# Issuing the next stack's load ahead of the wait for the maxima rows, in the second half of each self unit

## The chip, the cores and the metric

The kernel runs on one core of one Trainium2 chip. The metric is device time in microseconds. Before the change it is 513.12 us, the median of three runs (512.17 to 513.48).

## The reference

One decoder layer on x (8 batches, 256 tokens, width 128, float32) in three stages, each added to x: causal self attention with LoRA projections, windowed cross attention to ctx_1024, and an attention in which each token attends either to the tokens of class "pos" or to the others. All have 16 heads of dimension 8.

```python
x = x + self_attn(layernorm(x))            # causal; q, k, v, out = lora_linear
x = x + cross_attn(layernorm(x), ctx, ctx) # |i - j| <= 64, with biases
x = x + class_attn(layernorm(x))           # softmax over same-class keys
scores = einsum('bhqd,bhkd->bhqk', q, k) / sqrt(8)
attn   = softmax(where(mask, scores, -inf)) ; ctx = attn @ v ; out = ctx @ Wo
```

## The kernel before

**Units and halves.** A unit is one batch in one stage: 8 self units (0 to 7), 8 cross units (8 to 15), two idle ones, 8 class units. Each unit has 16 heads, worked in two halves of 8. Halves are numbered g = 2 * unit + h. Every engine runs the same loop over slots g, each slot cut into eight places p = 0 to 7, with tasks put at fixed places by the table `PLACES` (line 72) and `bench_tasks` (line 98).

**Precise scores from bfloat16.** q and k are float32. A unit's q and k (task `qk`, lines 664 to 681) are split into three bfloat16 parts each (ScalarE parts 1 and 2, VectorE part 3) and six products of parts are summed. For this the parts are stored to the scratch tensor `part_scr` in DRAM (`store_parts`, lines 469 to 478: six DMAs, 768 KB for a unit) and loaded back, rearranged, as a *stack*: for each head, 48 rows (8 dimensions x 6 terms) over the 256 positions, in `stk`. `stacks(g)` (lines 429 to 444) loads the 8 heads of half g in one DMA of 384 KB. `stk` has two buffers, so `stacks(g)` waits until the scores of half g-4 are done, and for the unit's part stores.

**Two passes.** The first pass (`first_pass`, lines 556 to 600) computes scores from rows 0 to 95 of the stack into `ps_a`; VectorE takes each row's negated maximum (`take_max`, line 926) into `nm`. When the 8 heads are done, the maxima are split into three bfloat16 parts, transposed by TensorE (task `max_rows`, line 645), copied by ScalarE to `mt` (line 800), stored by the sync engine to `max_scr` and loaded from there into rows 96 to 98 of the stack (`max_rows`, lines 455 to 467: one store of 12 KB, a wait till it has landed, two loads of 6 KB). The second pass (`second_pass`, lines 541 to 554) multiplies 99 rows, so the maximum is subtracted by the matmul, into `ps_b`; ScalarE exponentiates (line 862), GpSimd masks (line 1126 in self units), and `values_pass` (line 618) multiplies with the values.

**Who works on what in slot g.** TensorE, at place p: second pass of head p of half g; the chunks of the first pass of half g+2 that fall on p; in place 0 or so the second values pass of half g-1; then the tasks. A self half has six first-pass chunks, none at place 0 and the first at place 1; a cross half has eight, one at each place. The task `max_rows` for half g+1 comes at place 1 of an even self slot and at place 0 of an odd one. `qk` for unit n+2 comes at place 3 of an even slot, its parts at place 5.

**The sync engine** runs the same slots, in program order and without places. In slot g it loads one batch of ctx (g = 0 to 7) and weights (g = 2, 4, 5), then calls `max_rows(g+1)`, then `stacks(g+3)`, and in even slots then `store_parts(n+2)`. `max_rows(g+1)` begins with a wait until ScalarE has copied the transposed maxima. All these DMAs go through one queue, q1. What slot g brings in is used in slot g+1: the maxima rows by the second pass of half g+1 (line 546), the stack by the first pass of half g+3 (line 564).

Of the kernel before, what the change touches and what calls it, by code (L numbers as in the profile page):

```python
# [12 lines left out]
SELF, CROSS, CLASS, IDLE = "self", "cross", "class", "idle"  # L13
# [11 lines left out]
def layer_kernel(nc: bass.Bass, x, ctx_1024, L0_attn_wq, L0_attn_aq, L0_attn_bq, L0_attn_wk, L0_attn_ak,  # L25
# [32 lines left out]
    def kind(u):  # L58
        return UNITS[u][0] if 0 <= u < NU else IDLE

    def live(u):
        return kind(u) != IDLE
# [127 lines left out]
    def turn(task, u):  # L190
        return bench_order[(task, u)]
# [36 lines left out]
    with ExitStack() as ctx:  # L228
# [152 lines left out]
        def stack_sem(g):  # L381

            return stack_ready[g % 4]
# [31 lines left out]
        def _(sp):  # L415
            def rows(v):
                return v.rearrange("(a n) -> a n", a=1)
# [11 lines left out]
            def stacks(g):  # L429
                u, h0, buf = g // 2, HH * (g % 2), (g // 2) % 2  # L430

                sp.wait_ge(parts_stored, NSTORE * (part_order[u] + 1))
                if g - 4 >= 0 and live((g - 4) // 2):
                    sp.wait_ge(scores, HH * (half_no[g - 4] + 1))
                if g == 0:
                    sp.wait_ge(stack0_zero, 2)
                elif g < 4:
                    sp.wait_ge(stacks_zero, g)
                if g - 4 >= 0 and kind((g - 4) // 2) == CLASS:

                    sp.wait_ge(filled, turn("reg_scores", g - 4) + 1)
                sp.dma_start(stk[0:CLS, buf, h0:h0 + HH],
                             part_scr[u].rearrange("t (d h) s q -> (t d) h s q", d=HD)[:, h0:h0 + HH]
                             ).then_inc(stack_sem(g), 16)

            def class_rows(g):
                u, h0, buf = g // 2, HH * (g % 2), (g // 2) % 2
                wait_cleared(sp, "turn_class", 0)
                bb = UNITS[u][1]
                for s in range(2):  # L450
                    at = 2 * (B * s + bb)
                    c = cls_t[at:at + 2, :].unsqueeze(1).broadcast_to([2, HH, S])
                    sp.dma_start(stk[CLS:CLS + 2, buf, h0:h0 + HH, s, :], c).then_inc(stack_sem(g), 16)

            def max_rows(g):
                u, h0, buf = g // 2, HH * (g % 2), (g // 2) % 2
                wait_cleared(sp, "max_rows", g)
                n = maxima(g)
                sp.dma_start(max_scr[g, 0:3 * n], mt[0:3 * n, g % 2, :]).then_inc(max_stored, 16)
                sp.wait_ge(max_stored, max_store_count(g))  # L460
                m = max_scr[g, 0:3 * n].rearrange("(k m) q -> k m q", k=3)
                for t in range(NT):
                    sp.dma_start(stk[MROW:MROW + 3, buf, h0:h0 + HH, 0, P * t:P * (t + 1)],  # L463
                                 m[:, HH * t:HH * (t + 1)]).then_inc(max_ready[g % 2], 16)
                if kind(u) == CLASS:
                    c = m[:, NT * HH:].rearrange("k a c -> k (a c)").rearrange("k (h r) -> k h r", h=HH)
                    sp.dma_start(qx[MROW:MROW + 3, buf, h0:h0 + HH, :], c).then_inc(max_ready[g % 2], 16)

            def store_parts(u):
                for a, ready in enumerate((part1_ready, part2_ready, parts_ready)):  # L470
                    sp.wait_ge(ready, part_order[u] + 1)
                    for s in range(2):

                        at = [t for t in range(NTERM) if TERMS[t][s] == a]
                        step = at[1] - at[0] if len(at) > 1 else 1
                        dst = part_scr[u, at[0]:at[-1] + 1:step, :, s, :].rearrange("t r q -> r t q")
                        src = parts[:, a, s, :].unsqueeze(1).broadcast_to([P, len(at), S])
                        sp.dma_start(dst, src).then_inc(parts_stored, 16)

            def finish(b):  # L480
                wait_cleared(sp, "project", CLASS0 + b)
                sp.dma_start(out[b].rearrange("(t p) d -> p t d", p=P), xr[:, b]).then_inc(stored, 16)

            for g in SLOTS:
                n, h = g // 2, g % 2

                if 0 <= g < B:
                    sp.dma_start(ct[:, g], ctx_1024[g].rearrange("(t p) d -> p t d", p=P)).then_inc(ctx_in, 16)
                if g == 2:
                    for i, a in enumerate((L0_xattn_Wq, L0_xattn_Wk, L0_xattn_Wv, L0_xattn_Wo)):  # L490
                        sp.dma_start(w[:, 1, i, :], a).then_inc(w_in, 16)
                    sp.dma_start(w[:, 2, 0:3, :], L0_ffn_W_qkv.rearrange("i (a o) -> i a o", a=3)).then_inc(w_in, 16)
                    sp.dma_start(w[:, 2, 3, :], L0_ffn_W_proj).then_inc(w_in, 16)
                if g == 4:
                    for i, a in enumerate((L0_xattn_bq, L0_xattn_bk)):
                        sp.dma_start(qk_row[0:1, i, :], rows(a)).then_inc(small_in, 16)
                    sp.dma_start(v_col[:, :], L0_xattn_bv.rearrange("(d a) -> d a", a=1)).then_inc(small_in, 16)
                    for dst, a in ((o_bias[:, 0, :], rows(L0_xattn_bo)),
                                   (o_bias[:, 1, :], rows(L0_ffn_b_proj)),
                                   (g_row[:, :], L0_ffn_g_info[0, 0:1, :])):  # L500
                        sp.dma_start(dst, a.broadcast_to([P, D])).then_inc(small_in, 16)
                if g == -1:
                    stacks(2)
                if g == 5:
                    sp.wait_ge(qx_made, 2)
                    for k in range(2):
                        sp.dma_start(qx[CLS + k:CLS + k + 1], qx_cls[0:1, k]).then_inc(small_in, 16)
                if live((g + 1) // 2):
                    max_rows(g + 1)
                if 0 <= g + 3 and g + 3 != 2 and live((g + 3) // 2) and kind((g + 3) // 2) != CLASS:  # L510
                    stacks(g + 3)
                if n == CLASS0 - 2 and h == 1:

                    stacks(2 * CLASS0)
                    stacks(2 * CLASS0 + 1)
                    class_rows(2 * CLASS0)
                    class_rows(2 * CLASS0 + 1)
                elif kind((g + 3) // 2) == CLASS and g + 3 > 2 * CLASS0 + 1:
                    stacks(g + 3)
                    class_rows(g + 3)  # L520
                if h == 0 and kind(n + 2) in (SELF, CROSS):
                    store_parts(n + 2)
                if h == 1 and kind(n - 1) == CROSS:
                    store_parts(n - 1 + B + 2)
                if h == 1 and kind(n - 1) == CLASS:
                    finish(UNITS[n - 1][1])
# [749 lines left out]
```

## Time and profile before

| | |
|---|---|
| three timed runs | 512.17, 513.12, 513.48 us |
| profiled execution, its own time | 509.08 us |
| its span, first to last instruction | 507.3 us |
| mean granted TensorE clock | 0.945 of full |
| busy: TensorE, VectorE, ScalarE, GpSimd | 434.1, 355.5, 290.7, 164.5 us |
| packets on q1, share of 16 engines' span | 36.5% |

The times of single rows are microseconds from the start of the profiled span, so sums made from them compare with the profiled execution, not directly with the median of the three runs. In the names of engines PE is TensorE's matmul side, DVE VectorE, ACT ScalarE, POOL GpSimd, and SPq the sync engine's queue of DMA issues; L442 is line 442 of the kernel. A row of an SPq issue gives the time that the issue itself took, not the transfer.

### The profile page before, as it was taken

The numbers are of one execution on the slowest core, as the hardware profiler recorded it, in microseconds if no ns is written. First come the engines' busy times: TensorE is split into PE (matmuls) and PEld (weight loads), VectorE is DVE, ScalarE is ACT, GpSimd is POOL, SyncE is SP. The second block draws the span as 40 slices with busy tenths as digits, with TensorE's granted clock in tenths as the row PEclk, the third lists the DMA queues.
The fourth block names the chain that finished last, engine by engine and source line by source line (L and its number), as shares of the span: only waits on it lengthen the run. The fifth ranks groups of instructions, "written<-read, shape, count | busy, mean of one in ns | idle before, by whom it ended". The sixth has DMA issues, their size and how long they took to land.

```text
span 507.3 us, 13456 instructions
## 1 busy us (share of the span) xinstructions
PE 434.1 (86%) x4914; PEld 295.2 (58%) x4928; DVE 355.5 (70%) x870; ACT 290.7 (57%) x667; POOL 164.5 (32%) x310
## 2 busy tenths in 40 slices
PE   4478988898998998899999997536799999999996
PEld 3246665666665666676676664322466767666753
DVE  4276677777777786888888873546567878877732
ACT  2216665667575666676676657320356757666773
POOL 3912235633333263565565465310000000001000
PEclk9998999999999999999999999655579999999999
DMA  4454746552444243455455411502311322223100
GB/s 109 109 120 119 171 91 130 115 120 54 112 116 107 50 116 87 109 128 148 109 128 147 110 48 53 125 0 67 70 36 38 78 49 63 56 61 68 45 18 13
DMA packets 57861, 44.32 MB, mean 87 GB/s; under 512 B 10194, under 2 KB 55492, under 8 KB 55492
## 3 DMA queue, kind: packets, MB, share of 16 engines
q1 hardware_dynamic: 57268, 43.24, 36.5%
q8 instruction: 40, 0.66, 0.6%
q10 hardware_dynamic: 528, 0.22, 0.2%
q14 instruction: 25, 0.20, 0.2%
HBM read 22.64 MB, written 20.54 MB: 85 GB/s over the span
## 4 chain that ended last, share of the span: by engine, by line
PE 46%; DMA 20%; DVE 12%; issue 8%; ACT 5%; POOL 5%; SPq 4%; POOLq 0%; ACTq 0%; DVEq 0%
DMA stk<-part_scr 10%; PE ps_v L618 9%; PE ps_a L572 9%; PE ps_b L551 8%; DMA stk<-cls_t 5%; DMA max_scr<-mt 4%; DVE nm L926 4%; PE bench L705 2%; PE bench L680 2%; PE ps_a L586 2%; PE bench L681 2%; POOL pr L1132 2%; PE bench L645 1%; PE bench L715 1%; SPq L463 1%
## 5 line engine op out<-in xcount | busy, mean ns | idle before, releaser
L926 DVE TENSOR_REDUCE nm<-ps_a 128x2 f32<-128x512 f32 (+2 forms) x368 | 222.3, 638 | 65.3 <-PE ps_a L572 63.9
L862 ACT ACTIVATE pr<-ps_b 128x384 f32<-128x384 f32 (+1 forms) x384 | 196.6, 529 | 73.4 <-PE ps_b L551 70.5
L572 PE MATMUL ps_a<-stk 96*128 96x256 bf16 (+2 forms) x768 | 134.7, 267 | 13.3 <-DMA stk<-cls_t 8.2
L551 PE MATMUL ps_b<-stk 99*128 99x256 bf16 (+2 forms) x768 | 136.1, 261 | 6.6 <-ACT pr L862 4.5
L618 PE MATMUL ps_v<-pr,vv 128*32 128x256 f32 (+2 forms) x1536 | 90.2, 353 | 4.0 <-POOL pr L1132 2.0
L572 PEld LDWEIGHTS ps_a<-stk 96*128 96x128 bf16 x768 | 73.6, 102 | 33.7 <-DMA stk<-cls_t 11.4
L551 PEld LDWEIGHTS ps_b<-stk 99*128 99x128 bf16 x768 | 63.4, 99 | 32.6 <-ACT pr L862 12.6
L1132 POOL TENSOR_SCALAR_AFFINE_SELECT pr<-pr 128x256 f32<-128x256 f32 (+1 forms) x128 | 63.8, 530 | 43.0 <-ACT pr L862 43.0
L1126 POOL TENSOR_SCALAR_AFFINE_SELECT pr<-pr 128x1024 f32<-128x1024 f32 x32 | 35.3, 1105 | 79.2 <-ACT pr L862 79.2
L618 PEld LDWEIGHTS ps_v<-pr,vv 128*32 128x32 f32 x1536 | 41.6, 110 | 32.5 <-issue 10.5
L586 PE MATMUL ps_a<-mask_w,identb 128*128 128x384 bf16 x128 | 42.0, 328 | 9.6 <-DMA stk<-part_scr 7.9
L375 POOL TENSOR_TENSOR nm<-nm 128x18 f32<-128x18 f32 x16 | 3.5, 217 | 122.9 <-DVE nm L926 122.9
L800 ACT ACTIVATE mt<-bench 48x128 bf16<-48x128 bf16 (+1 forms) x48 | 12.9, 270 | 42.8 <-PE bench L645 42.5
L868 ACT ACTIVATE ot<-ps_v 128x512 f32<-128x512 f32 x48 | 28.7, 597 | 8.5 <-PE ps_v L618 8.5
L705 PE MATMUL bench<-ident,ot 128*128 128x128 f32 x192 | 30.5, 282 | 1.5 <-ACT ot L868 1.5
L1148 POOL TENSOR_TENSOR rs<-ve,neg_half 128x2 f32<-128x2 f32 x24 | 16.9, 706 | 33.0 <-DVE ve L951 24.6
L705 PEld LDWEIGHTS bench<-ident,ot 128*128 128x128 f32 x192 | 21.1, 142 | 9.3 <-issue 5.5
L978 DVE TENSOR_TENSOR rest<-bench,parts 128x512 f32<-128x512 f32 x16 | 11.0, 688 | 19.8 <-ACT parts L824 19.8
L834 ACT ACTIVATE vv<-bench 128x256 f32<-128x256 f32 x24 | 9.2, 384 | 27.0 <-PE bench L697 26.5
L1035 DVE TENSOR_TENSOR parts<-rest,parts 128x512 bf16<-128x512 f32 x24 | 16.5, 686 | 6.3 <-ACT parts L854 6.2
L1003 DVE RECIPROCAL rec<-bench 128x16 f32<-128x16 f32 x48 | 12.0, 250 | 12.6 <-PE bench L705 12.1
L586 PEld LDWEIGHTS ps_a<-mask_w,identb 128*128 128x128 bf16 x128 | 12.3, 96 | 13.7 <-DMA stk<-part_scr 10.3
(148 smaller groups left out, 505.0 us busy)
## 6 DMA issues: line engine op xcount, KB each, us to landing
stk<-part_scr SPq DMA_DIRECT2D x48, 384.0 KB
part_scr<-parts SPq DMA_DIRECT2D x48, 192.0 KB, 3.0
part_scr<-parts SPq DMA_DIRECT2D x48, 128.0 KB, 2.2
part_scr<-parts SPq DMA_DIRECT2D x48, 64.0 KB, 2.0
stk<-max_scr SPq DMA_DIRECT2D x96, 6.0 KB
ct<-in_ctx_dram SPq DMA_DIRECT2D x8, 128.0 KB, 3.8
out_dram<-xr SPq DMA_DIRECT2D x8, 128.0 KB, 3.7
xr<-in_x_dram SPq DMA_DIRECT2D x1, 768.0 KB, 5.3
```

The source lines that it names most:

```text
L551: last = pe.matmul(ps_b[:, i % 2, at:at + b - a], stk[0:KB, buf, h, 1, t * P:(t + 1) * P], stk[0:KB, buf, h, 0, a:b], start=True, stop=True)
L572: return pe.matmul(dst, stk[0:KA, buf, h, 0, t * P:(t + 1) * P], stk[0:KA, buf, h, 1, a:b], start=start, stop=True, skip_group_check=True)
L586: pe.matmul(bank[:, 0:2 * WW], identb[:, :], mask_w[:, :, :].rearrange("p a b -> p (a b)"), start=True, stop=False, skip_group_check=True)
L618: last = pe.matmul(ps_v[32 * j:32 * j + 32, quad, a:b], vv[:, buf, t, h, :], pr[:, (i + j) % RING, at:at + b - a], start=(t == 0), stop=Tr ...
L705: last = pe.transpose(bench[:, GV * i:GV * (i + 1)], ot[:, g % 2, q, P * t:P * (t + 1)], ident[:, :])
L862: act.activation(pr[:, i % RING, 0:wd], ps_b[:, i % 2, 0:wd], ACT.Exp, scale=SCALE).then_inc(exp_done, 1)
L868: act.activation(ot[:, g % 2, :, :], ps_v[:, :, :], ACT.Copy).then_inc(ot_ready, 1)
L926: dve.tensor_reduce(dst, src, AX.X, ALU.max, negate=True).then_inc(max_taken, 1)
L1035: dve.tensor_tensor(parts[:, 2, :, :], rest[:, :, :], parts[:, 1, :, :], ALU.subtract).then_inc(parts_ready, 1)
L1126: pool.affine_select(out=both, in_=both, compare_op=ALU.is_ge, fill=0.0, base=0, pattern=[[0, 4], [0, 2], [1, P]], channel_multiplier=-1). ...
L1132: last = pool.affine_select(out=v, in_=v, compare_op=ALU.is_ge, fill=0.0, base=base, pattern=[[0, 4], [s, m]], channel_multiplier=-s)
L1148: pool.tensor_tensor(rs[:, :], ve[:, :], neg_half[:, 0:NT], ALU.pow).then_inc(rstd_ready, 1)
```

## The change

In slots g = 3, 5, ..., 15 (second half of a self unit, not the first unit) `stacks(g + 3)` is called ahead of `max_rows(g + 1)`. In all other slots the order stays. No instruction is added or taken away, and no other engine's program changes.

```diff
+                stack_first = kind(n) == SELF and h == 1 and g > 1
+                if stack_first:
+                    stacks(g + 3)
                 if live((g + 1) // 2):
                     max_rows(g + 1)
-                if 0 <= g + 3 and g + 3 != 2 and live((g + 3) // 2) and kind((g + 3) // 2) != CLASS:
+                if 0 <= g + 3 and g + 3 != 2 and live((g + 3) // 2) and kind((g + 3) // 2) != CLASS and not stack_first:
                     stacks(g + 3)
```

## Rows read from the trace of the kernel before

**Rows 1.** The page's part 1: busy us, share of the span, instructions.

```profile
PE 434.1 (86%) x4914; PEld 295.2 (58%) x4928; DVE 355.5 (70%) x870; ACT 290.7 (57%) x667; POOL 164.5 (32%) x310
```

**Rows 2.** The page's part 4, the chain that ended last, shares by line.

```profile
DMA stk<-part_scr 10%; PE ps_v L618 9%; PE ps_a L572 9%; PE ps_b L551 8%; DMA stk<-cls_t 5%; DMA max_scr<-mt 4%; DVE nm L926 4%; PE bench L705 2%; PE bench L680 2%; PE ps_a L586 2%; PE bench L681 2%; POOL pr L1132 2%; PE bench L645 1%; PE bench L715 1%; SPq L463 1%
```

**Rows 3.** The chain in order of time, 114 to 122 us: start, us, what.

```profile
114.32 2.12 DMA max_scr<-mt
...
116.46 0.27 SPq L463
...
117.15 4.49 DMA stk<-part_scr
121.64 0.27 issue
```

**Rows 4.** Waits, 62 to 175 us: waiter <- releaser: total us, times, longest.

```profile
PE ps_a L572 <- DMA stk<-part_scr: 3.7, 4, 1.4
...
PE ps_b L551 <- ACT pr L862: 2.3, 7, 0.3
...
PE ps_a L586 <- DMA stk<-part_scr: 1.9, 2, 1.0
```

**Rows 5.** Windows: us, busy PE, PEld, DVE, ACT, POOL, clock, DMA share, GB/s.

```profile
112.00:128.50 16.50, 14.99 (x174) 10.54 (x166) 12.12 (x31) 10.88 (x25) 5.10 (x6) 1.00 0.42 101
```

**Rows 6.** Waits of the sync queue, whole span.

```profile
SPq L442 <- DMA part_scr<-parts: 6.7, 4, 4.7
```

**Rows 7.** Timeline of the sync queue, single issues: start, us, what.

```profile
61.06 0.45 SPq L478 DMA_DIRECT2D part_scr<-parts  x1
...
66.72 0.41 SPq L488 DMA_DIRECT2D ct<-in_ctx_dram  x1
...
112.14 0.44 SPq L478 DMA_DIRECT2D part_scr<-parts  x1
...
128.69 0.57 SPq L478 DMA_DIRECT2D part_scr<-parts  x1
...
133.11 0.32 SPq L442 DMA_DIRECT2D stk<-part_scr  x1
...
163.77 0.45 SPq L478 DMA_DIRECT2D part_scr<-parts  x1
```

**Rows 8.** Issue to landing, for 61.06, 66.72, 112.14, and 128.69 alike 163.77.

```profile
part_scr<-parts SPq DMA_DIRECT2D x1, 64.0 KB, 3.2
...
ct<-in_ctx_dram SPq DMA_DIRECT2D x1, 128.0 KB, 4.4
...
part_scr<-parts SPq DMA_DIRECT2D x1, 64.0 KB, 2.6
...
part_scr<-parts SPq DMA_DIRECT2D x1, 64.0 KB, 3.6
```

**Rows 9.** The chain in order of time, stack loads of slots 3 and 15.

```profile
66.34 4.45 DMA stk<-part_scr
...
168.66 4.53 DMA stk<-part_scr
```

**Rows 10.** The chain in order of time, 34 to 38 us: the maxima loads.

```profile
34.87 0.30 SPq L463
...
35.22 1.48 DMA stk<-max_scr
```

**Rows 11.** Timeline of TensorE, start of slot 10; in brackets the idle time before.

```profile
119.70 0.33 PE L551 MATMUL ps_b<-stk 99*128 99x256 bf16 x2
...
121.91 0.28 PE L572 MATMUL ps_a<-stk 96*128 96x128 bf16 x2 [0.83 <-DMA stk<-part_scr]
```

**Rows 12.** Timeline of TensorE, start of slot 16.

```profile
171.88 0.33 PE L551 MATMUL ps_b<-stk 99*128 99x192 bf16 x2
173.23 0.34 PE L586 MATMUL ps_a<-mask_w,identb 128*128 128x384 bf16 x1 [1.02 <-DMA stk<-part_scr]
```

**Rows 13.** Windows, a stretch at half clock; columns as in rows 5.

```profile
321.80:340.00 18.20, 8.34 (x38) 4.84 (x30) 8.86 (x31) 3.95 (x8) 1.57 (x3) 0.50 0.29 59
```

## The prediction

> I call a *half* one slot g of the main loop, as the code does. In slot g TensorE runs the second pass (scores for the exponentials) of half g and the first pass (scores for the row maxima) of half g+2. So the stack that the sync engine loads in slot g, stacks(g+3), and the maxima rows that it stores and loads there, max_rows(g+1), are both first used in slot g+1: the maxima rows by its first instruction, the second pass of head 0, the stack a little later, by the first chunk of the first pass. This pair of deadlines decides the case.
>
> **What bounds the kernel now.** I read the busy shares first [rows 1]: TensorE is busy 86% of the span, no other engine over 70%. Then the chain that ended last [rows 2]: a tenth of it is the load of stacks and 4% the store of maxima rows, so some transfers are on the path although the DMA queues have room. Then the chain in order of time around one boundary, slot 9 to 10 [rows 3]: maxima store issued at 114.32, landed 2.12 later at 116.44, the first of the two small loads issued at 116.46, the stack load issued at 117.15 and landed 4.49 later at 121.64, TensorE going on 0.27 behind that, at 121.91. The waits of TensorE in the stretch of the seven changed slots (g = 3, 5, ..., 15) confirm it [rows 4]: 3.7 us in four waits in front of a self first pass and 1.9 us in two in front of a cross one, 5.6 us in six waits; the seventh boundary (137.7) has none. That is all that an earlier stack can give back by itself: 5.6 us or 1.1%. A pair of slots (112.0 to 128.5) holds 15.0 us of TensorE work in 16.5 us [rows 5], so what is stalled at a boundary isn't made up for inside the pair.
>
> **What the change moves.** No instruction is added or removed. In seven slots the order on the sync queue becomes: stack load (one DMA of 384 KB), then maxima store (12 KB), wait for it, two maxima loads. Two queues are passed: the sequencer's own order, and the order of the DMA rings behind it, since all of these go out through the same queue q1.
>
> *When can the stack load go?* It waits for the scores of half g-1, which are done before slot g begins, and for the six part stores of unit n+2. Now that second wait costs almost nothing (6.7 us in four waits in the whole kernel, [rows 6]), because the engine has stood in the maxima wait before. Moved ahead it becomes the real one. In slot 9 the last part store is issued at 112.14 and lands 2.6 later [rows 7, 8], at 114.74: that is the new issue time, against 117.15 [rows 3], so the load goes out 2.4 us earlier. For slot 3: 61.06 + 3.2 = 64.26 against 66.34, 2.1 earlier. For slot 11: 128.69 + 3.6 = 132.29 against 133.11, 0.8 earlier. For slot 15: 163.77 + 3.6 = 167.37 against 168.66, 1.3 earlier [rows 7 to 9].
>
> *When do the maxima rows come?* Their store can be issued only after the stack load, and its packets stand behind 384 KB in the same rings. The trace has the same situation with another small transfer: in slot 3 the sync engine issues a stack load at 66.34, which lands 4.45 later at 70.79 [rows 9], and 0.38 us behind it a 128 KB load of ct, which takes 4.4 us, to 71.1 [rows 7, 8]: it lands with the stack, not before it. So I let the store land with the stack load, 4.5 us after its issue [rows 3, 9], where it now needs 2.12 [rows 3]. Bounds: 0.4 later, as the ct load; or 0.5 earlier, as 12 KB of data are done sooner. Then the two maxima loads: the first issued at 34.87, the second landed at 35.22 + 1.48 = 36.70 [rows 10], 1.83 us in all; 0.02 more for the sync engine's step from landing to issue [rows 3]. I take 1.9.
>
> *One boundary worked out, slot 9 to 10.* Stack load out at 114.74, landed 119.23, maxima rows usable at 121.13. TensorE wants them at 119.70, its first second-pass matmul of slot 10 [rows 11]. New stall: 1.4 us. The stack is there by then, so the old stall of 0.83 [rows 11] goes. From the first second-pass matmul to the first pass it takes 121.91 - 119.70 - 0.83 = 1.38 us of work, so the first pass now starts at 122.51 instead of 121.91: 0.6 us later.
>
> *The same for all.* Written in general, the new first pass starts at P + D + 1.9 + 1.38, the old one at S + D + 0.27 (the 0.27 is the row behind the landing, [rows 3]), with P the landing of the last part store, S the old issue of the stack load, D its duration, which drops out. A self boundary gets later by 3.0 - (S - P): you pay 3.0 us for the maxima rows' trip and get back how much sooner the stack leaves. For slot 3 that is 3.0 - 2.1 = +0.9, slot 9 +0.6, slot 11 +2.2. The last two (g = 13, 15) lead into a cross slot, where the first chunk comes at once: 173.23 - 171.88 - 1.02 = 0.33 us of work [rows 12] and some 0.05 behind the landing (168.66 + 4.53 = 173.19, [rows 9]), so 2.2 - (S - P); slot 15: 2.2 - 1.3 = +0.9. Mean of the four worked out: 1.15; times seven boundaries, 8.0 us. The delays add up, since everything that P of the next pair hangs on (the qk task, the parts, the part stores) comes behind the stalled point in TensorE's order.
>
> *What is covered.* A stall lets ScalarE catch up; TensorE's waits for its exponentials between 62 and 175 us are 2.3 us in seven waits [rows 4], and I let 0.3 us of them go, with the rest as a lower bound. Issue time on the sync engine, 0.3 us for the moved DMA [rows 7], is hidden: it stands in waits anyway. The even slots, the cross and class halves keep their order. Sum: 8.0 - 0.3 = about +8 us (bounds from the terms: +3, with the store landing 0.5 earlier seven times and half of ScalarE's waits gone; +12, with 0.4 later each time and slots as bad as slot 11).
>
> A rule of the Trainium skill would turn this around. The chain shows 4.5 us for a 384 KB stack load [rows 3, 9]. "DMA: Bandwidth & Descriptors", section "Anatomy of one DMA — SWDGE (gpsimd) path", fits a DMA as about 2.0 us plus bytes over 436 GB/s; for 393,216 bytes I estimate 2.9 us from it. With that, the maxima rows of slot 10 would be usable at about 119.5, before TensorE wants them, and the change would be a gain of the old stalls. The trace disagrees with its 4.49.
>
> **The rivals.**
> 1. *The maxima store isn't held up by the stack load* (other side, faster). The point from which it decides: the store lands within about 3 us of the stack's issue. Then it goes out 0.4 behind the stack, takes its old 2.1 and the loads 1.9: in slot 9 114.74 + 4.4 = 119.1, before 119.70, and the old stalls go: -5.6 us, less a little for slots where P is late, -5. Time 508. For it: data of 12 KB alone need 1.4 to 2.1 us. Against it: the ct load in the same position [rows 8].
> 2. *The stalls swap evenly* (no change): later maxima rows cost what the earlier stack gives, because a stalled TensorE finds ScalarE and VectorE further ahead; VectorE has 12.1 and ScalarE 10.9 us of work in a pair of 16.5 [rows 5]. That would need about 1.1 us per boundary hidden, against 0.3 that I find. Time 513 to 514.
> 3. *The clock falls.* At each boundary TensorE will stand idle 1.4 to 2.9 us, at most 1.0 to 1.4 now in this stage. Its granted clock is full here and 0.50 between 321.8 and 340, where TensorE is busy 8.3 of 18.2 us [rows 13]. If the new gaps brought such a stretch into the self stage, TensorE's 15 us of each pair could at most double: over 525, near 550. Against it: gaps of 1.4 us leave the clock full today, and the share stays high. The Trainium skill's "TensorE: Matmul & The Clock Gate", section "HAM oscillation — how this bites in real kernels", tells of just this, DMA waits between bursts that take the clock down each time; no row here shows it for gaps this short.
> 4. *The change does nothing*, as the stack load's own wait holds it till the old time: P would have to be at or behind S; the four pairs show 0.8 to 2.4 us between them, so it would show as a loss anyway.
>
> **How the numbers follow.** The sum is made against the profiled execution: 509.1 us (span 507.3 and 1.8 around it), so 517 there. The three timed runs lie higher (median 513.12), and since nothing in the sum depends on that offset, I predict 513.1 + 8 = 521. About 0.3%, 1.5 us, is what a measurement can tell from no change. Chances: the forecast (slower by 3 to 12 us) 0.77; rival 1, 0.07; rival 2 with rival 4, 0.07; rival 3, 0.05; slower but outside my bounds for other reasons 0.04. Hence faster 0.07, same 0.07, slower 0.86. The range that holds eight in ten takes the main case, widened a little at the foot for rival 2: 515 to 526.
>
> **What would show it.** In the profile of the changed kernel: at the seven boundaries TensorE's second pass waits 1.4 to 2.9 us for the load of maxima rows, and the waits for the stack vanish in the even slots from 4 to 16; on the sync queue the stack's wait for part stores grows by several us; the maxima store takes about 4 to 5 us from issue in these slots instead of 1.4 to 2.4; self pairs last 17 to 18.5 us instead of 16.5; cross and class stages as before. I am wrong if the maxima store lands well before the stack, if the second pass doesn't wait, or if the pairs keep their length in spite of the waits.

## The result, and the profile after

The changed kernel takes 520.28 us (median of four runs, 516.79 to 521.49) against 512.64 for the kernel before in the same runs. The ratio is 1.0137 with a 95% interval of 1.0083 to 1.0191: 7.0 us slower, between 4.3 and 9.8 (the ratio is that of the mean times; the medians lie 7.6 us apart). The profiled execution took 521.49 us; its span is 519.7 us against 507.3, so the two profiles differ by 12.4 us. The profiled execution of before lies 3.6 us under its median, that of after 1.2 above its own. The profiles show where the time is; its size is the timed one.

Read as [rows 2], the page's part 4 of the changed kernel:

```profile
DMA max_scr<-mt 9%; PE ps_b L554 8%; PE ps_v L621 8%; PE ps_a L575 8%; DMA stk<-part_scr 6%; DMA stk<-cls_t 4%; DVE nm L929 4%; DMA part_scr<-parts 4%; SPq L478 3%; DMA stk<-max_scr 2%; PE bench L683 2%; PE bench L708 2%; PE ps_a L589 2%; PE bench L684 2%; POOL pr L1135 2%
```

The stack load fell from 10% to 6% of the chain; the maxima store rose from 4% to 9%, and the part stores (4%) and the maxima loads (2%) are new in this list. (TensorE's second pass, L551 before, is L554 now; other lines below the edit moved by 3.) The waits between 62 and 185 us, which answer to [rows 4]:

```profile
PE ps_b L554 <- DMA stk<-max_scr: 12.3, 7, 2.8
...
PE ps_b L554 <- ACT pr L865: 2.3, 7, 0.3
```

The 5.6 us of waits for the stack are gone from this stretch; 12.3 us in seven waits for the maxima rows stand in their place, one for each moved load. Here is the boundary from slot 9 to 10 in the chain in order of time, to be laid beside [rows 3]:

```profile
123.59 4.12 DMA max_scr<-mt
...
127.72 0.25 SPq L463
...
128.01 1.56 DMA stk<-max_scr
...
129.61 0.34 PE ps_b L554 x2
```

and what the sync queue issued for it, as in [rows 7]:

```profile
118.46 3.32 SPq L478 DMA_DIRECT2D part_scr<-parts  x6
123.16 0.33 SPq L442 DMA_DIRECT2D stk<-part_scr  x1
123.59 0.37 SPq L459 DMA_DIRECT2D max_scr<-mt  x1
127.72 0.58 SPq L463 DMA_DIRECT2D stk<-max_scr  x2
```

The store of 12 KB takes 4.12 us where it took 2.12. From the stack's issue at 123.16 to TensorE's second pass at 129.61 it is 6.45 us. The seven boundaries in TensorE's timeline, idle time before them in brackets:

```profile
71.82 0.50 PE L554 MATMUL ps_b<-stk 99*128 99x256 bf16 x2 [2.17 <-DMA stk<-max_scr]
91.50 0.34 PE L554 MATMUL ps_b<-stk 99*128 99x256 bf16 x2 [2.40 <-DMA stk<-max_scr]
111.73 0.34 PE L554 MATMUL ps_b<-stk 99*128 99x256 bf16 x2 [2.82 <-DMA stk<-max_scr]
129.61 0.34 PE L554 MATMUL ps_b<-stk 99*128 99x256 bf16 x2 [0.49 <-DMA stk<-max_scr]
147.85 0.34 PE L554 MATMUL ps_b<-stk 99*128 99x256 bf16 x2 [2.34 <-DMA stk<-max_scr]
165.72 0.34 PE L554 MATMUL ps_b<-stk 99*128 99x256 bf16 x2 [0.42 <-DMA stk<-max_scr]
184.85 0.34 PE L554 MATMUL ps_b<-stk 99*128 99x192 bf16 x2 [1.71 <-DMA stk<-max_scr]
```

From one to the next it is 17.9 to 20.2 us. Last the windows from the second pass of half 2 to that of half 18, columns as in [rows 5], first before:

```profile
52.34:189.92 137.58, 123.90 (x1339) 87.18 (x1348) 102.30 (x254) 88.64 (x207) 54.51 (x78) 1.00 0.47 107
```

and after, with three short pieces out of it:

```profile
71.60:74.90 3.30, 2.86 (x24) 1.48 (x25) 0.00 (x0) 0.98 (x2) 0.00 (x0) 0.50 0.29 76
92.10:95.40 3.30, 3.08 (x28) 1.71 (x22) 0.69 (x1) 1.35 (x4) 3.14 (x3) 0.50 0.00 0
112.60:115.90 3.30, 3.08 (x28) 1.92 (x20) 0.69 (x1) 1.25 (x3) 0.00 (x0) 0.50 0.02 4
...
52.79:201.71 148.92, 128.60 (x1338) 89.31 (x1348) 101.56 (x254) 89.41 (x207) 54.42 (x78) 0.97 0.43 99
```

The stretch of the seven slots is 11.3 us longer (148.92 against 137.58), nearly all of the difference between the spans. At the first three of the seven stalls (2.17, 2.40 and 2.82 us) TensorE's granted clock fell to its lower level, 0.50, for a short while; at the 2.34 us in front of 147.85 it stayed at full. The same matmuls were busy 4.7 us longer (128.60 against 123.90), and in the same stretch its waits for transfers grew by 7.1 us (13.3 against 6.2); less 1.2 us for GpSimd that it no longer waits, that is near the 11.3. So two things had to be told apart: the order of the transfers, and the clock.

### The profile page after: what moved, and what is told of

It reads as the page before. It is cut to its first block, busy times and chain, and to the rows that moved or that the text cites. A ratio compares the mean times of both kernels' runs of the same rounds, so it can differ in the third digit from the quotient of the medians.

```text
span 519.7 us, 13456 instructions
## 1 busy us (share of the span) xinstructions
PE 439.4 (85%) x4914; PEld 298.9 (58%) x4928; DVE 354.7 (68%) x870; ACT 290.9 (56%) x667; POOL 164.3 (32%) x310
## 4 chain that ended last, share of the span: by engine, by line
PE 43%; DMA 26%; DVE 10%; issue 7%; SPq 6%; ACT 5%; POOL 2%; ACTq 0%; POOLq 0%; DVEq 0%
DMA max_scr<-mt 9%; PE ps_b L554 8%; PE ps_v L621 8%; PE ps_a L575 8%; DMA stk<-part_scr 6%; DMA stk<-cls_t 4%; DVE nm L929 4%; DMA part_scr<-parts 4%; SPq L478 3%; DMA stk<-max_scr 2%; PE bench L683 2%; PE bench L708 2%; PE ps_a L589 2%; PE bench L684 2%; POOL pr L1135 2%
## 5 line engine op out<-in xcount | busy, mean ns | idle before, releaser
L554 PE MATMUL ps_b<-stk 99*128 99x256 bf16 (+2 forms) x768 | 138.0, 264 | 20.0 <-DMA stk<-max_scr 14.6
L621 PE MATMUL ps_v<-pr,vv 128*32 128x256 f32 (+2 forms) x1536 | 92.4, 360 | 2.5 <-POOL pr L1135 1.8
L575 PEld LDWEIGHTS ps_a<-stk 96*128 96x128 bf16 x768 | 74.7, 103 | 33.1 <-DMA stk<-cls_t 9.9
L554 PEld LDWEIGHTS ps_b<-stk 99*128 99x128 bf16 x768 | 63.3, 100 | 48.4 <-DMA stk<-max_scr 16.1
L1204 POOL TENSOR_TENSOR xr<-xr,o_bias 128x128 f32<-128x128 f32 x32 | 13.9, 456 | 22.0 <-DVE xn L962 16.2
```

The source lines that it names most:

```text
L554: last = pe.matmul(ps_b[:, i % 2, at:at + b - a], stk[0:KB, buf, h, 1, t * P:(t + 1) * P], stk[0:KB, buf, h, 0, a:b], start=True, stop=True)
L575: return pe.matmul(dst, stk[0:KA, buf, h, 0, t * P:(t + 1) * P], stk[0:KA, buf, h, 1, a:b], start=start, stop=True, skip_group_check=True)
L621: last = pe.matmul(ps_v[32 * j:32 * j + 32, quad, a:b], vv[:, buf, t, h, :], pr[:, (i + j) % RING, at:at + b - a], start=(t == 0), stop=Tr ...
```

## The experiments

I call the first theory *transfer order* (in the expectations it is "ring-order theory"): the maxima store lands only with the 384 KB stack load that goes ahead of it. Rivals: the sync engine's wait for the part stores is what costs; the clock is. A ratio is to the kernel before in the same runs. Three dots in a cut of code mark lines left out.

**Store ahead of the stack.** `max_rows` takes the stack as an argument and issues it between its store and its wait, in the seven slots:

```diff
                 sp.dma_start(max_scr[g, 0:3 * n], mt[0:3 * n, g % 2, :]).then_inc(max_stored, 16)
+                if between is not None:
+                    stacks(between)
                 sp.wait_ge(max_stored, max_store_count(g))
...
-                if stack_first:
-                    stacks(g + 3)
                 if live((g + 1) // 2):
-                    max_rows(g + 1)
+                    max_rows(g + 1, g + 3 if stack_first else None)
```

> In the seven changed slots the order on the sync queue is maxima store, stack load, wait for the store, maxima loads. Ring-order theory: the store goes ahead of the 384 KB and lands in 1.4 to 2.2 us as before; the stack leaves at the landing of the part stores instead of 0.8 to 2.4 us later; the two maxima loads stand behind the stack and land with it, 4.4 to 4.8 us after its issue plus 0.2. At slot 10 that is 114.8 + 4.6 = 119.4, before TensorE's 119.7. So the stalls of 2.2 to 2.8 us for the maxima rows shrink to under 0.5 us, most of the old 5.6 us of stack waits go too: 3 to 5 us faster than the kernel before (508 to 510). Rival (the loss comes from the sync engine standing in the wait for the part stores): the maxima loads are still issued only after that wait, so they stay late and the time stays above 516.

Measured: 507.10 us, ratio 0.9912 (0.9876 to 0.9947), 4.5 us faster than before. The boundary from slot 9 to 10 in its chain:

```profile
116.00 2.28 DMA max_scr<-mt
...
118.29 0.25 SPq L465
...
118.58 3.25 DMA stk<-max_scr
...
121.88 0.34 PE ps_b L554 x2
```

The store is back at 2.28 us with the stack load issued 0.42 us behind it. Now the 6 KB maxima loads are behind the stack, and they take 3.25 us instead of 1.5: the delay has moved to them. But the trip now begins at the store, ahead of the wait for the part stores, and the rows come sooner: TensorE's waits for them from the second pass of half 2 to that of half 18 are 3.0 us in four waits instead of 12.3 in seven. The rival with the wait for the part stores falls in its simple form: that wait still stands ahead of the maxima loads.

**A quarter of the stack.** The changed kernel, with 2 of 8 heads loaded in the seven slots. It leaves out the loads of the other six heads, so its result is not the layer's; only its times are read:

```diff
-                sp.dma_start(stk[0:CLS, buf, h0:h0 + HH],
+                hh = 2 if g in (6, 8, 10, 12, 14, 16, 18) else HH
+                sp.dma_start(stk[0:CLS, buf, h0:h0 + hh],
...
```

> The changed kernel, but in the seven slots the stack load brings only 2 of 8 heads (96 KB instead of 384 KB), so part of the scores of those halves is computed from old data. Ring-order theory: the maxima store lands with the smaller load, about 2.8 to 3.3 us after the stack's issue instead of 4.4 to 4.9, the stall in front of the second pass falls from 2.2 to 2.8 us to 0.5 to 1.3 us, and the time falls by 7 to 10 us to about 511 to 514. Rival (the wait for the part stores is what costs, or the store is slow beside any load): store 4.1 us as in the changed kernel, time 519 to 522.

Measured: 503.96 us in one execution, lower than expected. Slot 3 in its chain:

```profile
60.37 3.77 DMA part_scr<-parts
...
64.16 0.33 SPq L443
...
64.53 2.04 DMA max_scr<-mt
```

The same order and the same wait for the part stores, and the store takes 2.04 us instead of 4.22: what it waits for is the bulk ahead of it. That the kernel is faster even than the one before is no surprise, as the stack is smaller and lands sooner too, but no run takes that apart.

**Only the wait.** The order of before, with the wait for the part stores put ahead of `max_rows` in the seven slots:

```diff
+                if kind(n) == SELF and h == 1 and g > 1:
+                    sp.wait_ge(parts_stored, NSTORE * (part_order[(g + 3) // 2] + 1))
                 if live((g + 1) // 2):
                     max_rows(g + 1)
```

> The kernel before, with its order kept (maxima store, wait, loads, then stack), but in the seven slots the sync engine first waits for the unit's part stores, as the moved stack load now makes it do. Ring-order theory: the store still lands 1.4 to 2.3 us after its issue, the maxima rows stay 0 to 1 us ahead of TensorE, so the second pass waits little (under 2 us in all against 12.3); but the stack load goes out later by the time between ScalarE's copy and the landing of the part stores, 0.5 to 1.4 us at each boundary (6.4 us over seven), and the first pass waits for it. So a loss of 3 to 6 us against the kernel before, in the waits for the stack and not in those for the maxima rows. Rival (the wait for the part stores is the whole of the changed kernel's loss): 7 to 8 us slower, with the second pass waiting for the maxima rows.

Measured: 519.31 us, ratio 1.0126 (1.0079 to 1.0174), 6.5 us slower, more than I expected and as much as the changed kernel. Its waits:

```profile
PE ps_a L574 <- DMA stk<-part_scr: 7.0, 6, 1.8
PE ps_a L588 <- DMA stk<-part_scr: 3.1, 2, 1.9
```

TensorE doesn't wait for the maxima rows in this stretch; it waits 10.1 us for the stack, where it waited 6.2 in the same stretch of the kernel before. So the loss is as large as the changed kernel's, but it is another loss: the wait ahead of everything makes the whole trip (store, loads, stack) start at the landing of the part stores. A part of it is the clock, which fell twice in this profile (142.0 to 145.0 and 179.5 to 182.5, 0.50): TensorE was busy 126.74 us in the stretch against 123.90. The changed kernel's trip starts at that landing too, but with the stack first. Each of the two costs about 7 us against the order before, in which the store, when it is ready, does not stand behind that wait.

The changed kernel's own trace shows this hold too. ScalarE's copy to `mt`, which makes the store ready, and the store's issue, in slots 3 and 13:

```profile
63.82 0.27 ACT L803 ACTIVATE mt<-bench 48x128 bf16<-48x128 bf16 x1 [0.46 <-PE bench L648]
...
65.82 0.91 SPq L459 DMA_DIRECT2D max_scr<-mt  x1
...
159.47 0.27 ACT L803 ACTIVATE mt<-bench 48x128 bf16<-48x128 bf16 x1 [0.46 <-PE bench L648]
...
159.76 0.44 SPq L459 DMA_DIRECT2D max_scr<-mt  x1
```

In slot 3 the store was ready 1.7 us before it could go, in slot 13 it went at once. Over the seven slots the five in which it was held back, by 0.9 to 2.0 us, are the five with stalls of 1.7 to 2.8 us; the two in which it was not (9 and 13) have the stalls of 0.49 and 0.42. So the loss has two parts, the hold behind the wait and the slow landing behind the bulk. Each is shown by a run (this one, and the quarter stack); their shares in the 7 us were not measured.

**The store through ScalarE's queue**, twice. First issued by ScalarE right behind its copy to `mt`, with the sync engine's own store left out in these slots:

```diff
+                    if g in (4, 6, 8, 10, 12, 14, 16):
+                        wait_cleared(act, task, g)
+                        act.dma_start(max_scr[g, 0:n], mt[0:n, g % 2, :]).then_inc(max_stored, 16)
```

> The changed kernel, but the maxima store of the seven halves is issued by ScalarE on its own queue right behind its copy to mt; the sync engine issues the stack load, waits for the store, issues the loads. Ring-order theory (order within the queue of the sync engine): the store goes out at the old time, up to 1 us before the stack, and lands in 2 to 3 us; the maxima loads go out behind the stack and land with it; stall under 0.5 us; 2 to 5 us faster than the kernel before, less some 0.5 us of issue time on ScalarE per store: 508 to 513. Rival (the DMA engines themselves are what the store waits for, whatever the queue): the store lands with the stack again, 4 us, and the time stays at 518 to 521.

Measured: 510.02 us, ratio 0.9986 (0.9950 to 1.0023). The stalls went (1.4 us in two waits), the loss too, but there is no clear gain against the kernel before. It doesn't tell queue from engines, since the store left ahead of the stack in nearly every slot. So a second version, in which ScalarE also waits for the part stores and does one tiny activation first:

```diff
                         wait_cleared(act, task, g)
+                        act.wait_ge(parts_stored, NSTORE * (part_order[(g + 2) // 2] + 1))
+                        act.activation(warm[:, :], ident[0:1, 0:1], ACT.Exp)
```

> The maxima store on ScalarE's own queue again, but ScalarE too waits for the part stores and does one tiny activation first, so that the store goes out just behind the stack load, with its 384 KB in flight, as in the changed kernel, only through another queue. If order within the one queue is what held the store up, it now lands 1.4 to 2.5 us after its issue, ahead of the stack. If the 16 DMA engines are what it waits for, whatever the queue, it lands with the stack again, 3.9 to 4.6 us after its issue. The time says little (ScalarE stands still up to 1.4 us at each of seven boundaries): 510 to 520.

Measured: 518.53 us in one execution. Its timeline at slot 3, and the chain there:

```profile
64.47 0.33 SPq L442 DMA_DIRECT2D stk<-part_scr  x1
...
64.55 0.33 ACTq L809 DMA_DIRECT2D max_scr<-mt  x1
```

```profile
64.55 4.47 DMA max_scr<-mt
```

Issued 0.08 us behind the stack load, on another engine's queue, the store still takes 4.47 us. A second queue doesn't help. The packets show where it waits: q1 is the sync engine's queue, q10 here ScalarE's (packets, MB, share of the 16 DMA engines), first from 65.5 to 66.8 us, then from 66.8 to 68.3:

```profile
q1 hardware_dynamic: 40, 0.33, 103.6%
...
q1 hardware_dynamic: 20, 0.03, 15.8%
q10 hardware_dynamic: 64, 0.01, 10.8%
```

(A packet counts whole where it starts, hence 103.6%.) In the first of these stretches 40 packets of the load start on the 16 engines and none of the store; its 64 packets come among the load's last ones. So the 12 KB stand behind the 384 KB although their queue is another, and the idea that order within one queue alone holds the store up fell. By what rule the engines keep that order the packets don't show.

**Filling the stall.** Eight matmuls of 128x512 into a score bank that is overwritten, issued ahead of the wait for the maxima rows in the changed kernel's seven halves (the wait for ScalarE's exponentials moves ahead of them too):

```diff
+                if c == 0 and g in (4, 6, 8, 10, 12, 14, 16):
+                    for _ in range(8):
+                        pe.matmul(ps_b[:, i % 2, :], identb[:, :], mask_c[:, :, :].rearrange("p a b -> p (a b)"),
+                                  start=True, stop=True)
...
```

> The changed kernel with eight matmuls of 128x512 into a score bank that is overwritten at once, issued in the stall in front of the second pass of the seven halves (some 1.7 us at full clock). Clock theory: the three stretches at half clock in the self stage (from 71.5, 92.0 and 112.5 us in the profile) go, and the time falls by about 2 to 3 us, to 517 to 518. Rival (the low stretches cost nothing, as TensorE isn't what bounds there): time the same within 1 us, or up to 1 us more where the fill outlasts the stall.

Measured: 522.23 us, ratio 1.0215 (1.0141 to 1.0289); no gain. In its profile the pieces behind the first stalls are at full clock, and so is the whole stretch, from the second pass of half 2 to that of half 18 (last line):

```profile
70.00:74.00 4.00, 3.00 (x39) 1.98 (x39) 0.90 (x2) 1.74 (x4) 0.00 (x0) 1.00 0.25 64
90.00:94.00 4.00, 3.36 (x40) 2.16 (x40) 1.29 (x2) 2.12 (x6) 3.76 (x4) 1.00 0.14 37
107.00:111.00 4.00, 4.00 (x42) 2.31 (x41) 1.23 (x4) 1.74 (x4) 0.00 (x0) 1.00 0.01 3
...
51.48:199.70 148.22, 136.18 (x1392) 92.45 (x1404) 101.54 (x254) 89.41 (x207) 54.41 (x78) 1.00 0.42 98
```

The stretch lasts 148.22 us with the clock at full, and 148.92 in the changed kernel, where it fell three times; before it was 137.58. So the clock is not what the change costs. The maxima rows came as late as in the changed kernel; at three of the seven boundaries the fill ended last, by up to about 0.5 us, which is a cost of the fill. The interval leaves no room for the gain of 2 to 3 us that I expected.

**One boundary alone.** The changed order in slot 11 only, first in one execution, then timed, then timed with the fill in that one stall:

```diff
-                stack_first = kind(n) == SELF and h == 1 and g > 1
+                stack_first = g in (11,)
```

> The changed order in slot 11 alone. By the prediction's sum this boundary costs most: no wait for the stack stood there before (nothing to give back), and the maxima rows come some 2.4 us after TensorE wants them; the six other boundaries keep their waits for the stack. From the second pass of half 10 to that of half 12 the profile should show 18 to 18.7 us instead of 16.5, the other pairs as in the kernel before. A boundary that costs under 1 us would say that the loss comes from the repetition (each stall making the next pair's part stores late), not from the single boundary.

> The kernel with the changed order in slot 11 alone once more, now timed. Its first look showed the pair at 19.1 us, the maxima rows 2.6 us late, and behind it a stretch of 10.2 us at half clock in which the next pair took 21.3 us instead of 17.4. Ring-order theory alone: one boundary of +2 to 2.6 us, so 0.4 to 0.5% slower (515 to 516 where the kernel before has 513). If the fall of the clock behind the stall is the rule, about 5 us slower (0.9 to 1.1%), and the profile shows a half-clock stretch from 135 to 140 us again.

> The same with eight matmuls of 128x512 into a score bank that is overwritten at once, issued in the stall in front of the second pass of half 12 alone. The maxima rows are late as before. Clock theory: no half-clock stretch behind this boundary, next pair 17 to 18 us, and 2 to 3 us less than the run before it if that one shows the stretch in most of its executions. Rival (the clock costs nothing): the same time as the run before it, within its interval.

Measured: 517.45 us in the one execution; 517.07 timed, ratio 1.0069 (1.0034 to 1.0104), 3.5 us; with the fill 518.01, ratio 1.0108 (1.0061 to 1.0155). The pair of slots that ends with the moved boundary, and the pair behind it, as windows: the one execution,

```profile
120.60:139.72 19.12, 15.16 (x167) 10.53 (x166) 13.08 (x35) 11.25 (x26) 5.19 (x6) 0.98 0.38 86
139.72:161.06 21.34, 20.08 (x172) 14.26 (x175) 11.62 (x28) 11.38 (x27) 5.86 (x7) 0.78 0.32 77
```

and the timed kernel's profile:

```profile
121.45:140.12 18.67, 15.44 (x169) 10.53 (x166) 13.08 (x35) 11.25 (x26) 5.19 (x6) 1.00 0.39 88
140.12:157.40 17.28, 16.27 (x174) 11.65 (x175) 11.63 (x28) 11.28 (x27) 5.87 (x7) 1.00 0.41 96
```

Before, these pairs took 16.5 and 17.3 us. The boundary costs 2.2 to 2.6 us. In the first profile the clock then fell and the next pair cost 4 us more; in the same program's second profile, with a stall as long (2.39 us against 2.57), it did not. A fall of the clock behind such a stall can happen and can cost, then, but it isn't the rule, and the fill brings nothing that its interval shows. The timed 3.5 us (1.7 to 5.3) lie between the 2.2 of the one profile and the 6.6 of the other. Nor does a fall need the moved boundary. In the second profile the clock fell behind a wait of 1.84 us in a slot that has the order of before:

```profile
89.36 0.39 PE L579 MATMUL ps_a<-mask_c,identb 128*128 128x512 bf16 x1 [1.84 <-DMA stk<-part_scr]
...
90.80:94.00 3.20, 3.20 (x15) 2.35 (x13) 1.38 (x2) 1.44 (x4) 2.81 (x6) 0.50 0.04 9
```

**The better order everywhere.** Store, stack, wait, loads in every slot whose stack is a self or cross one; then in the class slots too, with the two class rows behind the stack:

```diff
...
+                due = 0 <= g + 3 and g + 3 != 2 and live((g + 3) // 2) and kind((g + 3) // 2) != CLASS
+                between = due and g > 1 and live((g + 1) // 2)
                 if live((g + 1) // 2):
-                    max_rows(g + 1)
+                    max_rows(g + 1, g + 3 if between else None)
-                if 0 <= g + 3 and g + 3 != 2 and live((g + 3) // 2) and kind((g + 3) // 2) != CLASS:
+                if due and not between:
                     stacks(g + 3)
```

```diff
+                late = kind((g + 3) // 2) == CLASS and g + 3 > 2 * CLASS0 + 1 and not (n == CLASS0 - 2 and h == 1)
-                between = due and g > 1 and live((g + 1) // 2)
+                between = (due and g > 1 or late) and live((g + 1) // 2)
...
```

> The order maxima store, stack load, wait for the store, maxima loads in every slot from 2 on whose stack is a self or a cross one, also in even slots and in the cross stage. Ring-order theory: in the cross stage the waits of 0.5 to 1.7 us for the stack at each second boundary shrink by what the stack leaves sooner (0.8 to 1.3 us between the landing of the part stores and the old issue): 4 to 8 us less than with the order in seven slots alone, 500 to 503, if the maxima loads behind the stack land in time (they have 1.9 us of slack in the cross stage, and lose about 2 of it). Rival (even slots: the part stores stand behind a stack that now leaves 1.8 us sooner and land sooner too): up to 3 us more gain. If the maxima loads come late instead, 506 to 509.

> As the run before it, and in the class slots too: maxima store, stack, two class rows, wait, maxima loads. Ring-order theory: the class rows, which end the waits in front of the first pass (3 us or so at several boundaries), leave 2 us sooner, while the maxima loads land behind three larger transfers; class halves want them at the start of the slot, some 3 us before the stack. Gain of up to 8 us more, or a loss of 1 to 2 us at each of 14 boundaries if the maxima rows become the last to come. I expect about no change against the run before it, 498 to 508.

Measured: 505.62 us, ratio 0.9861 (0.9817 to 0.9905), 7.1 us faster than before, and 500.04 us, ratio 0.9722 (0.9658 to 0.9785), 14.3 us faster. The first is at the weak end of my 500 to 503. The second I had expected to change nothing against the first, and it is the best of all. Its waits over the whole span:

```profile
PE ps_a L583 <- DMA stk<-part_scr: 7.3, 1, 7.3
PE ps_b L558 <- DMA stk<-max_scr: 5.8, 7, 1.8
...
PE ps_a L579 <- DMA stk<-cls_t: 3.3, 1, 3.3
```

Of the waits of over 1 us for a stack one of each kind is left, at the start of the kernel and of the class stage; the kernel with the order in self and cross slots alone still has 8.3 us in six waits for class rows. The maxima loads behind three larger transfers were late in one class slot alone, by 1.3 us at 354.7: I had the deadlines there wrong.

## Why the prediction was right, and where it wasn't

*Which deadline decides.* Right. The two transfers are first used within 2.2 us of each other, the one due first was put last, and the wait moved from the first pass to the second [rows 11].

*The stack leaves at the landing of the part stores.* Right, in slot 3 to 0.02 us:

```profile
62.11 3.32 DMA part_scr<-parts
...
65.45 0.33 SPq L442
```

The stack's wait for part stores rose from 6.7 us in four waits [rows 6] to 19.3 in eleven.

*The store lands with the stack.* Right, by the ct load's example [rows 8], with 4.1 to 4.9 us at the seven boundaries. I took the sync engine's one queue for the reason; the store through ScalarE's queue was held up as well, so the one queue is not the reason; its packets run behind the load's on the same 16 engines. The term itself was a little small: the store landed 0.2 us behind the stack (0.5 once), which is 1.5 us over seven boundaries that I had at zero.

*From landing of the part stores to the second pass.* 6.35 to 6.4 us predicted (4.45 to 4.5 and 1.9); in slot 3 71.82 - 65.43 = 6.39. Right.

*The rule on a DMA's cost.* The fit in the Trainium skill's "DMA: Bandwidth & Descriptors" ("Anatomy of one DMA — SWDGE (gpsimd) path") would have made this 2.9 us for the load, an estimate from it, and the change a gain. That fit is for DMAs issued by GpSimd, and these go out through the sync engine. The trace disagreed before the change and does after it: 4.4 to 4.8 us for 384 KB in all seven.

*The price of one boundary.* Slot 11 was worked out at +2.2; alone it measured +2.2 and +2.6 in profiles. In the changed kernel the pair that ends with it grew by 1.7 (18.24 us against 16.50). The sum for seven, +8, stands beside 7.0 us timed (4.3 to 9.8). It took the mean of four boundaries for all seven; by the same rule the other three (slots 5, 7 and 13, where the stack went out 1.6, 1.2 and 1.2 us behind the landing of the part stores) come to +1.4, +1.8 and +1.0, and the sum to 8.9, so the shortcut brought the forecast 0.9 us nearer to the timed loss than its own rule would have. In the profiles the whole is 12.4, above the forecast's bound of 12; that the timed figure lies so near to 8 is in part luck, as several of the points below were off.

*The stalls at each boundary.* Partly wrong: 1.4 to 2.9 us predicted at all seven; five were 1.7 to 2.8, two were 0.49 and 0.42. I had set each stall against TensorE's old arrival and the old landing of the part stores. That landing varies: the last 64 KB store needs 1.8 us in slot 9 of the changed kernel where it needed 2.6 [rows 8], and 3.3 in slot 3. In the new order this landing stands in the cycle itself, so a pair is the trip of 6.4 us plus whatever it takes from the second pass to that landing, and a short landing leaves less stall. The pairs' length missed too: 17 to 18.5 us predicted, 17.9 to 20.2 measured in the profile. One cause is the base. I took 16.5 us for every self pair from one window, but the others before last 16.1 to 18.3, and the longest pair after was the longest self pair before:

```profile
85.34:103.60 18.26, 15.07 (x167) 10.55 (x167) 13.80 (x31) 10.88 (x25) 12.91 (x25) 1.00 0.54 110
```

In its place stand the 20.2 us from 91.50 to 111.73. Against their own lengths before, the seven pairs that end with a moved boundary grew by 0.5 to 3.0 us. The lower clock is in three of them.

*What a stall covers.* I let 0.3 us of TensorE's waits for exponentials go. They stayed at 2.3 us in seven waits [rows 4]: nothing is covered there.

*The clock.* I gave its fall 5% as a rival of +12 us and more, with the argument that gaps of 1.4 us leave it full. It fell three times in the profile, for a short while each time, and in the kernel with the store ahead of the stack it fell at 95.8, at the end of a gap of 1.16 us; the kernel before has the same gap at 95.3 and kept the clock. "TensorE: Matmul & The Clock Gate" of the Trainium skill ("HAM oscillation — how this bites in real kernels") tells of such falls behind waits on transfers, in a kernel with longer waits than these. The fill showed that it isn't what the change costs. As a mechanism it was likelier than I said, and as a price smaller.

*The other side.* Rival 1, the store not held up, was wrong for this order, and its size was about right for the order that does free the store: 508 for it, 507.1 measured. That is in part chance, as there the maxima loads were the ones held up, which the rival did not have.

What stays open: why the last part store's landing varies between 1.7 and 4 us, and why the clock falls behind one stall and not behind another of the same length. What the 12.4 us between the two profiles have beyond the timed 7.0 wasn't taken apart; 4.8 of it is that one profiled execution lay under its median and the other above.

## What to carry to other kernels

When two transfers become ready at nearly the same time, issue first the one that is due first or that has a second trip behind it, however small, and put the bulk in the time in which you would wait for its landing: store, bulk load, wait, dependent loads. Ask of a moved issue what its own wait will now hold up behind it. In this kernel a large load in front cost a small transfer about the large one's whole time, on the same queue and on another. The bulk of 384 KB moved ahead cost 7 us, its wait alone moved ahead 6.5; the same bulk moved between gained 4.5, and 14.3 where every slot had it.

## What the runs showed of the hardware that I had not expected

A store of 12 KB issued on ScalarE's queue 0.08 us behind a 384 KB load on the sync queue landed 4.4 to 4.5 us later, with the load, where it takes 1.4 to 2.4 us by itself. A load of 96 KB in the place of the 384 KB lands about 2.2 us after its issue against 4.4 to 4.8, so a quarter of the bytes takes half the time. And the lower clock behind a stall of 2.2 to 2.8 us came in three of the four such stalls of the changed kernel, and in one of two of the kernel with one moved boundary. Shorter waits were followed by it too, 1.84 and 1.16 us in two other profiles, while waits of up to 1.4 us were not in the self stage before.
